# Evacuations and element-wise work taken from ScalarE to VectorE in a two-layer hybrid transformer

**Trace summary.** One profiled execution on the slowest core, in us unless ns is written; L12 is line 12 of the kernel. 1 busy time (PEld: TensorE's weight loads), 2 busy tenths in 40 slices (PEclk: granted clock), 3 DMA queues, 4 the chain that ended last, 5 costly groups with the idle time before them and its releaser, 6 DMA issues. The chain is left out here.

```text
span 22610.1 us, 168712 instructions; the slowest of 8 cores (21357.6 to 22610.1 us)
## 1 busy us (share of the span) xinstructions
PE 17552.0 (78%) x66436; PEld 6939.2 (31%) x66436; DVE 4594.6 (20%) x8196; ACT 4637.2 (21%) x5112; POOL 695.2 (3%) x937
## 2 busy tenths in 40 slices
PE   4444466568769998997996546559998998998999
PEld 1111111123323333443332213323433343343343
DVE  5444431111111111112111111121111112112111
ACT  2222388311111111111113340001111111111111
POOL 0000000011100000000000000000000000000000
PEclk7776655788888887888886666667887887887887
DMA  3222200599982322332333533172332332232233
GB/s 51 49 49 45 35 15 8 122 173 214 214 179 103 123 115 106 119 134 113 119 122 86 91 73 57 42 166 97 123 114 99 119 123 102 110 127 112 102 125 116
DMA packets 711139, 2368.08 MB, mean 105 GB/s; under 512 B 92784, under 2 KB 584848, under 8 KB 585952
## 3 DMA queue, kind: packets, MB, share of 16 engines
q0 software_dynamic: 500512, 478.16, 15.3%
q1 hardware_dynamic: 141888, 1140.90, 13.6%
q10 hardware_dynamic: 67968, 738.23, 8.4%
HBM read 2515.09 MB, written 318.77 MB: 125 GB/s over the span
## 5 line engine op out<-in xcount | busy, mean ns | idle before, releaser
L1220 PE MATMUL F_pg<-F_hf,F_cb 128*128 128x512 bf16 x16384 | 4392.9, 430 | 338.3 <-DMA F_cb<-wu 320.9
L1104 PE MATMUL F_pd<-F_cb,F_mid 128*128 128x512 bf16 x16384 | 4279.1, 431 | 208.6 <-DVE F_mid L1255 180.6
L1230 PE MATMUL F_pu<-F_hf,F_cb 128*128 128x512 bf16 x16384 | 4299.8, 423 | 0.0
L1246 ACT ACT_TABLE_LOAD x1024 | 1313.8, 1283 | 11703.4 <-PE F_pu L1230 8748.9
L1220 PEld LDWEIGHTS F_pg<-F_hf,F_cb 128*128 128x128 bf16 x16384 | 1732.9, 107 | 2823.0 <-issue 2436.0
L1104 PEld LDWEIGHTS F_pd<-F_cb,F_mid 128*128 128x128 bf16 x16384 | 1736.2, 107 | 2678.6 <-issue 2327.5
L1230 PEld LDWEIGHTS F_pu<-F_hf,F_cb 128*128 128x128 bf16 x16384 | 1716.0, 106 | 2375.9 <-issue 1944.5
L1253 DVE TENSOR_TENSOR F_m<-F_sbf,F_pu 128x512 bf16<-128x512 bf16 x1024 | 704.5, 688 | 7690.3 <-ACT F_sbf L1246 7690.3
L1124 DVE TENSOR_TENSOR F_xa<-F_xa,F_pd 128x512 f32<-128x512 f32 x1024 | 704.6, 688 | 3722.1 <-PE F_pd L1104 2729.1
L335 PE MATMUL a_b<-a_murs,g_on 1*128 1x512 bf16 x256 | 148.4, 580 | 990.2 <-DVE a_murs L315 831.6
L560 ACT ACT_TABLE_LOAD x640 | 821.1, 1283 | 234.5 <-PE a_s L547 225.2
(11 more groups left out here) (186 smaller groups left out, 9317.4 us busy)
## 6 DMA issues: line engine op xcount, KB each, us to landing
F_cb<-cwg SPq DMA_DIRECT2D x224, 2048.0 KB, 12.2
F_cb<-cwu ACTq DMA_DIRECT2D x224, 2048.0 KB, 12.4
F_cb<-cwd SPq DMA_DIRECT2D x112, 2048.0 KB, 10.7
F_cb<-cwd ACTq DMA_DIRECT2D x112, 2048.0 KB, 16.5
b_cb<-qkv POOLq DMA_DIRECT2D x192, 512.0 KB, 9.5
F_cb<-wg POOLq DMA_DIRECT2D x128, 512.0 KB, 26.6
F_cb<-wu POOLq DMA_DIRECT2D x128, 512.0 KB, 39.6
cwg<-F_cb SPq DMA_DIRECT2D x32, 2048.0 KB, 13.0
```

Of the source, the lines that this page charges most:

```text
L1104: ins = t.matmul(pdx[:, :], mid[:, fc * 512 + tc * 128: fc * 512 + (tc + 1) * 128], cbs[bi][:, fc * 512:(fc + 1) * 512], start=(fc == 0), ...
L1220: ins = t.matmul(pg[par][:, :], cbG[:, dc * 512 + fi * 128:dc * 512 + (fi + 1) * 128], h_fm[:, dc * 512:(dc + 1) * 512], start=(dc == 0), ...
L1230: ins = t.matmul(pu[par][:, :], cbU[:, dc * 512 + fi * 128:dc * 512 + (fi + 1) * 128], h_fm[:, dc * 512:(dc + 1) * 512], start=(dc == 0), ...
L1246: k.i("ac", sc.activation(sbf[:, :], pg[par][:, :], AF.Silu))
```

**Timings so far.**

- time before, median of 2 runs: 22803.2 us (22740.2 to 22866.1)
- profiled execution: its own time: 22611.7 us
- span of its slowest core (5), granted TensorE clock: 22610.1 us, 0.759
- span of its fastest core (0), granted TensorE clock: 21357.6 us, 0.798
- PE busy, share of the span: 17552.0 us, 78%
- VectorE busy, share of the span: 4594.6 us, 20%
- ScalarE busy, share of the span: 4637.2 us, 21%
- of it, table loads of silu (L1246): 1313.8 us, 1024 of 1283 ns
- TensorE's wait for ScalarE's V evacuation in B1 (L1411): 127.0 us

**Reference program.**

```python
def attn_a(h):                      # 16 heads of 128
    q, k, v = h @ Wq.T, h @ Wk.T, h @ Wv.T
    q = layer_norm(q * gamma + beta) * 128 ** -0.5    # per head
    k = layer_norm(k * gamma + beta)
    attn = where(tril, (q @ k.T) ** 2, 0)
    o = (attn @ v) / (attn.sum(-1)[..., None] + EPS)
    return o @ Wo.T
def ffn(h):                         # 8 experts, all used; 2 have a low-rank part
    w = router_weights(h, Wr, temperature)
    gate, up = h @ Wg[e], h @ Wu[e] # experts 0, 1: + (h @ Ga) @ Gb, + (h @ Ua) @ Ub
    mid = silu(gate) * up
    out = mid @ Wd[e]               # experts 0, 1: + (mid @ Da) @ Db
    return sum_e w[e] * out[e]
def attn_b(x):                      # one head of 2048, softmax
    xn = layer_norm(x) * gamma + beta
    q, k, v = split(xn @ qkv, 3)
    return softmax(causal(q @ k.T / sqrt(2048))) @ v @ o_proj + x
x = x + attn_a(layer_norm(x)); x = x + ffn(layer_norm(x))
x = x + attn_b(layer_norm(x)); x = x + ffn(layer_norm(x))
```

**Modification.** ScalarE's evacuations of PSUM and its squares are done by VectorE: the affine evacuation of B1's transposes, the scale, shift and square of A1's S1, the V evacuations in A1 and B1, and A2's squares (a scaled copy, then a product). ScalarE keeps the square roots, the router, the softmax's exponential and silu. In the FFN the work on a gate/up pair is split in two: VectorE copies gate and up from PSUM to SBUF as bf16 after each pair, and after each fourth pair ScalarE does four silus in one function and VectorE eight products. The routing weights (`pw`) are copied to SBUF as f32 once for each expert, and the second product reads this copy. Waits of TensorE follow the engine that now does the work.

```diff
 # emit_transpose_tile, affine (B1)
-                tgt = k.i("ac", sc.activation(
-                    hfm_write(dc), ps[:, 0:128],
-                    AF.Identity, scale=gs_fn(dc), bias=bb_fn(dc)))
+                tgt = k.i("dv", v.tensor_scalar(
+                    hfm_write(dc), ps[:, 0:128], gs_fn(dc), bb_fn(dc),
+                    ALU.mult, ALU.add))
 # phase_A1, S1
-                k.i("ac", sc.activation(esq[:, eo:eo + 512], pqs[par][:, :],
-                                        AF.Identity, scale=gam_a[:, 0:1],
-                                        bias=bet_a[:, 0:1]))
-                pipe[("e", n)] = k.cnt["ac"]
-                k.w(sc, "a", "ac")
-                k.i("ac", sc.activation(esq[:, eo + 512:eo + 1024],
-                                        esq[:, eo:eo + 512], AF.Square))
+                k.i("dv", v.tensor_scalar(esq[:, eo:eo + 512], pqs[par][:, :],
+                                          gam_a[:, 0:1], bet_a[:, 0:1],
+                                          ALU.mult, ALU.add))
+                pipe[("e", n)] = k.cnt["dv"]
+                k.w(v, "v", "dv")
+                k.i("dv", v.tensor_tensor(esq[:, eo + 512:eo + 1024],
+                                          esq[:, eo:eo + 512],
+                                          esq[:, eo:eo + 512], ALU.mult))
 # phase_A1, V (phase_B1 alike)
-                        k.i("ac", sc.activation(
+                        k.i("dv", v.tensor_copy(
                             V_tm[:, tcg * 2048 + cbg * 512:
                                  tcg * 2048 + (cbg + 1) * 512],
-                            pv[:, :], AF.Identity))
+                            pv[:, :]))
 # phase_A2, emit_sq
-                        k.i("ac", sc.activation(
-                            at[:, (j % 2) * 512:(j % 2 + 1) * 512],
-                            psc[j % 2][:, :], AF.Square, scale=QSCALE_A))
+                        k.i("dv", v.tensor_scalar(at2[:, sl], psc[j % 2][:, :],
+                                                  QSCALE_A, None, ALU.mult))
+                        k.w(v, "v", "dv")
+                        k.i("dv", v.tensor_tensor(at[:, sl], at2[:, sl],
+                                                  at2[:, sl], ALU.mult))
 # phase_FFN, once for each expert
+                    k.i("dv", v.tensor_copy(pw_sb[:, :], pw[:, :]))
 # phase_FFN, after each gate/up pair (_emit_gateup is now _emit_gu_mm)
-        k.i("ac", sc.activation(sbf[:, :], pg[par][:, :], AF.Silu))
...
-        k.i("dv", v.tensor_tensor(m1[:, :], sbf[:, :], pu[par][:, :], ALU.mult))
-        k.w(v, "v", "dv")
-        k.i("dv", v.tensor_tensor(mid[:, fc * 512:(fc + 1) * 512], m1[:, :],
-                                  pw[:, :], ALU.mult))
+        k.i("dv", v.tensor_copy(c1[:, fi * 512:(fi + 1) * 512], pg[par][:, :]))
+        k.w(v, "v", "dv")
+        k.i("dv", v.tensor_copy(c2[:, fi * 512:(fi + 1) * 512], pu[par][:, :]))
 # after each fourth pair
+def _emit_gu_tail(k, blk, cbg, c1, c2, pw_sb, mid, pw_cp, gu_state):
+    fis = list(range(4))
+
+    def _(sc):
+        for fi in fis:
+            fc = cbg * 4 + fi
+            k.w(sc, "a", "dv", gu_state[("cp", fc)])
+            k.i("ac", sc.activation(c1[:, fi * 512:(fi + 1) * 512],
+                                    c1[:, fi * 512:(fi + 1) * 512], AF.Silu))
+            gu_state[("silu", fc)] = k.cnt["ac"]
+    blk.scalar(_)
+
+    def _(v):
+        k.w(v, "v", "dv", pw_cp)
+        for fi in fis:
+            fc = cbg * 4 + fi
+            k.w(v, "v", "ac", gu_state[("silu", fc)])
+            k.i("dv", v.tensor_tensor(c2[:, fi * 512:(fi + 1) * 512],
+                                      c1[:, fi * 512:(fi + 1) * 512],
+                                      c2[:, fi * 512:(fi + 1) * 512], ALU.mult))
+            k.w(v, "v", "dv")
+            k.i("dv", v.tensor_tensor(mid[:, fc * 512:(fc + 1) * 512],
+                                      c2[:, fi * 512:(fi + 1) * 512],
+                                      pw_sb[:, :], ALU.mult))
+            gu_state[("crel", fi)] = k.cnt["dv"]
+    blk.vector(_)
```

More of the change, by code:

```diff
@@ L141, in emit_transpose_tile, with _ @@
             gs_fn, bb_fn = affine
-            def _(sc, dc=dc, bank=bank, ps=ps):
-                k.w(sc, "a", "pe")
-                tgt = k.i("ac", sc.activation(
-                    hfm_write(dc), ps[:, 0:128],
-                    AF.Identity, scale=gs_fn(dc), bias=bb_fn(dc)))
-                tp_state[bank] = ("ac", tgt)
-            blk.scalar(_)
+            def _(v, dc=dc, bank=bank, ps=ps):
+                k.w(v, "v", "pe")
+                tgt = k.i("dv", v.tensor_scalar(
+                    hfm_write(dc), ps[:, 0:128], gs_fn(dc), bb_fn(dc),
+                    ALU.mult, ALU.add))
+                tp_state[bank] = ("dv", tgt)
+            blk.vector(_)
 def load_cb_raw(k, blk, src4d, cb, buf, wsem):
@@ L222, in _ @@
                 if prev:
-                    k.w(t, "t", "ac", prev)
+                    k.w(t, "t", "dv", prev)
                 for dc in range(NDC):
@@ L236, in S1 @@
             eo = par * 1024
-            def _(sc):
-                k.w(sc, "a", "pe", pipe[("mm", n)])
+            def _(v):
+                k.w(v, "v", "pe", pipe[("mm", n)])
                 prev = pipe.get(("apply", n - 2))
                 if prev:
-                    k.w(sc, "a", "dv", prev)
-                k.i("ac", sc.activation(esq[:, eo:eo + 512], pqs[par][:, :],
-                                        AF.Identity, scale=gam_a[:, 0:1],
-                                        bias=bet_a[:, 0:1]))
-                pipe[("e", n)] = k.cnt["ac"]
-                k.w(sc, "a", "ac")
-                k.i("ac", sc.activation(esq[:, eo + 512:eo + 1024],
-                                        esq[:, eo:eo + 512], AF.Square))
-            blk.scalar(_)
-            pipe[("e2", n)] = k.cnt["ac"]
+                    k.w(v, "v", "dv", prev)
+                k.i("dv", v.tensor_scalar(esq[:, eo:eo + 512], pqs[par][:, :],
[6 more added lines that the diff above has]
+                                          esq[:, eo:eo + 512], ALU.mult))
+            blk.vector(_)
+            pipe[("e2", n)] = k.cnt["dv"]
         def S2(n, job):
@@ L257, in _ @@
             def _(t):
-                k.w(t, "t", "ac", pipe[("e2", n)])
+                k.w(t, "t", "dv", pipe[("e2", n)])
                 prev = pipe.get(("stfree", n - 1))
@@ L473, in phase_A1, with _ @@
                     mm_t = k.cnt["pe"]
-                    def _(sc, tcg=tcg, cbg=cbg, mm_t=mm_t):
-                        k.w(sc, "a", "pe", mm_t)
-                        k.i("ac", sc.activation(
+                    def _(v, tcg=tcg, cbg=cbg, mm_t=mm_t):
+                        k.w(v, "v", "pe", mm_t)
+                        k.i("dv", v.tensor_copy(
                             V_tm[:, tcg * 2048 + cbg * 512:
                                  tcg * 2048 + (cbg + 1) * 512],
-                            pv[:, :], AF.Identity))
-                    blk.scalar(_)
-                    pipe["v_evac"] = k.cnt["ac"]
+                            pv[:, :]))
+                    blk.vector(_)
+                    pipe["v_evac"] = k.cnt["dv"]
                 cbbuf[cbp].mark("pe", k.cnt["pe"])
@@ L492, in phase_A2 @@
         at = E(nc.sbuf_tensor("a2_at", [128, 1024], BF16))
+        at2 = E(nc.sbuf_tensor("a2_at2", [128, 1024], BF16))
         zi = E(nc.sbuf_tensor("a2_zi", [128, 512], F32))
@@ L555, in emit_sq, with _ @@
                 def emit_sq(j):
-                    def _(sc, j=j):
+                    def _(v, j=j):
                         if j >= 2:
-                            k.w(sc, "a", "pe", oz_pe[j - 2])
-                        k.w(sc, "a", "pe", sc_t[j])
-                        k.i("ac", sc.activation(
-                            at[:, (j % 2) * 512:(j % 2 + 1) * 512],
-                            psc[j % 2][:, :], AF.Square, scale=QSCALE_A))
[L563 to L566, removed]
+                            k.w(v, "v", "pe", oz_pe[j - 2])
+                        k.w(v, "v", "pe", sc_t[j])
+                        sl = slice((j % 2) * 512, (j % 2 + 1) * 512)
+                        k.i("dv", v.tensor_scalar(at2[:, sl], psc[j % 2][:, :],
[3 more added lines that the diff above has]
+                                                  at2[:, sl], ALU.mult))
+                        if j >= 4 * b:
                             mm = j - 4 * b
-                            k.w(v, "v", "ac", sq_done[j])
+                            k.w(v, "v", "dv")
                             k.i("dv", v.tensor_tensor(
-                                at[:, (j % 2) * 512:(j % 2 + 1) * 512],
-                                at[:, (j % 2) * 512:(j % 2 + 1) * 512],
+                                at[:, sl], at[:, sl],
                                 am[:, mm * 512:(mm + 1) * 512], ALU.mult))
-                            sq_done[j] = k.cnt["dv"]
-                            sq_sem[j] = "dv"
-                        blk.vector(_)
```

(92 more changed lines are left out.)

**Estimate beforehand.** FFN bound by TensorE's granted clock, attention by ScalarE's table reloads before evacuations; 255 + 150 + 330 + 75 - 205 = 605 us saved, giving 22,190 us, 8 in 10 between 21,750 and 22,500.

**Outcome.** Faster: a run takes 2.8% less time than it did.

The changed kernel takes 22,002.6 us (median of 12 executions, 21,411.6 to 22,165.3) against 22,672.1 us of the kernel before (10 executions, 22,212.3 to 22,866.1), 670 us less; the ratio is 0.9724 with a 95% interval of 0.963 to 0.9818. The kernel is quicker beyond the noise, but whether by more than 2% is not settled. The clock that TensorE is granted in the FFN stages differs between cores and executions by more than the change is worth (F2 took 6344 to 7495 us on the eight cores of one execution of the kernel before), so what follows compares stages, and FFN stages only where the granted level was the same.

What follows compares the result with a forecast made beforehand.

Steps and rivals of the forecast that it cites:

- A1: squares and V: Projections of attention A: VectorE squares itself instead of waiting for ScalarE, saving 255 us; V evacuations save about 75 us.
- A2: Scores of attention A: ScalarE's 1438 us become 1363 us on VectorE, 75 us less.
- B1: transposes and V: Projections of attention B: TensorE's waits for transposes shrink by some 330 us, for V evacuations by about 75 us.
- FFN, both stages: Expert ends: two copies and four tiles' products follow the last matmul; with weight-row copies, about 205 us lost over 64 passes.
- The reciprocal of each head: In the scores of attention A: 3.36 us per head, now in VectorE's same queue, within 64 x 5.5 us.
- The longer waits: End of each expert's gate and up part: TensorE waits about 6.8 us instead of 3.76, 3 us more in 64 passes.
- the copies of the weight row: FFN: copying each expert's routing weights, counted within the loss of about 205 us without a separate size.
- The strongest way to no gain: FFN stages: TensorE's granted clock falls by 0.02, taking back all the gain, 22,800 us; slower was given 0.04.

**Why the prediction was right.**

**The main cause.** The kernel before paid one table load of 1.28 us for each function given to ScalarE (the body of one `blk.scalar`), and each evacuation in A2 (the scores of attention A), in B1 (the projections of attention B) and in the V projections was a function of its own, with TensorE waiting behind it. The change takes ScalarE out of these chains: on core 5 A1 (the projections of attention A) lost 317 us, A2 156 and B1 429, and the FFN part of the change gave back about 200. That the reload is what counts in A2 and in B1's transposes, and not the engine, was shown by a kernel that left all work on ScalarE and only put the squares of a head for 512 queries, and the 16 evacuations of a transposed tile, into one function each: A2 fell from 1449 to 837 us, B1 from 1752 to 1433 us, and the kernel took 21,899.7 us beside 22,720.8 us of the kernel before. That is 821 us less, where the attention part of the change alone gained 706 on the same chip; the executions of the two overlap. In A2, VectorE is the slower choice once the reloads are gone (1293 against 837 us). For A1's scale and square, and for the V evacuations, no run took load and engine apart; there the load as the cause is argued from its 1.28 us. For V the numbers fit: TensorE's wait went from 127.0 to 56.6 us over 64 tiles, 1.10 us a tile, less than the load that went, and VectorE's copy is the slower one (692 against 597 ns).

The Trainium skill's page "ScalarE: Activation LUTs", section "What ACT_TABLE_LOAD costs", gives about 1283 ns for the load; this trace agrees (1283 ns in every group). The Trainium skill's page "ScalarE activation tables: per-element evaluation and per-set limits", section "Table sets in the compiler and the runtime", says that the loads are placed block by block; the counts agree, 640 loads for 640 squares in as many functions and 64 when there were 64.

**Term by term** (stages of core 5; FFN at full speed of the clock):

| term | predicted, us | measured, us |
|---|---|---|
| A1: squares and V | -255 - 75 = -330 | 2722.6 to 2405.7: -317 |
| A2 | -75 | 1449.1 to 1293.3: -156 |
| B1: transposes and V | -330 - 75 = -405 | 1752.3 to 1323.6: -429 |
| FFN, both stages | +205 | +88 + 112 = +200 |
| sum | -605 | -701 |
| time, medians | -605 | -670 |

**A1 and B1** were right in mechanism and, on core 5, within 10% in size; over the eight cores A1 lost 271 to 320 us and B1 394 to 483. The forecast took the wait for ScalarE's square and scale, less VectorE's own 1.2 us a slot, and all but VectorE's own share of the waits for evacuations. VectorE's wait for ScalarE's square in A1 went from 406.9 to 14.3 us, TensorE's wait in B1's transposes from 343.0 to 42.7 us, and its waits for a V evacuation in A1 from 127.0 to 56.6 us.

**A2** was right in sign and half the size. The forecast added up VectorE's time for a block of 128 keys (1.4 us, or 1.85 where it is masked) and for the end of each head with its reciprocal (5.5 us): 1363 us. By the starts of VectorE's instructions on core 5 of the changed kernel the 384 unmasked blocks took 1.28 us each on average (median 1.15), the masked ones 1.68 and the end of a head 5.7. So the block was sized too high, by 0.12 to 0.17 us, some 90 us over 640 blocks, and the end of a head about right. The forecast gave no working for its 1.4 us; VectorE's two instructions take 0.687 + 0.426 us, and it waits 52.9 and 67.8 us before them over the 640. VectorE waits only 47 us for the scores, so in the blocks TensorE hardly held it up: it was granted 0.73 of full speed in A2 instead of 0.56, and its matmuls for the output fell from 556 to 460 ns. The reciprocal of each head does stand in the way, as foreseen: 214.9 us busy and 99.3 us of waiting before it, in a stage of 1293 us.

**The FFN** was right in mechanism: two copies and the products of four tiles now follow the last gate/up matmul, and from it to the first down matmul it takes 6.3 us (6.8 predicted) instead of 3.76. That 205 us forecast meet 200 measured is partly luck. The longer waits are 163 us over the 64 passes (192 predicted), and the copies of the weight row, which the forecast also counted, cost at most 7 us in F2 (6355 us with them and VectorE's order put right, 6348 in the kernel before); the other 37 us, which I put down to TensorE's lower clock behind the longer waits, were not in the forecast. It is VectorE's order that costs this, not the two copies: with the products of the first three tiles put ahead of the last copies the wait went back to 3.81 us a pass and F2, on a core at full speed, from 6460 to 6355 us, where the kernel before takes 6348. With the FFN part alone the kernel took 22,977.3 us, 257 more than before.

**The strongest way to no gain**, a granted clock lower by 0.02, did not come: the slowest core of the profiled execution had 0.782, against 0.759 before, and on a chip where both kernels ran, the slowest cores had a median of 0.781 over eight executions of the changed kernel and 0.765 over eleven of the kernel before. But the clock does blur the sum, and that the end-to-end gain of 670 us lies so near to the 605 forecast is in part luck. With the attention part alone the stages lost 883 us on core 5 and the kernel only 706 us; on a second chip it lost 825 us. F2 took 6344 to 7495 us on the eight cores of one execution of the kernel before, with a granted clock of 0.95 on core 0 and 0.79 on core 5. Whether quicker attention stages make TensorE spend less of the FFN at full speed, or the executions merely differed, stays open. The forecast time, 22,190 us, is 187 us above the measured one; 131 of these are the kernel before, which took 22,803 us in the two runs the forecast started from and 22,672 beside the changed kernel.

**What to carry to other kernels.**

Count the table loads beside the activations: if there are as many loads as activations although all compute the same (640 for 640 squares here), the loads follow how the program is cut into `blk.scalar` bodies, and one body for several activations removes them without moving any work. Before work goes to another engine, try that first; here it left A2 at 837 us where it takes 1293 with VectorE. One body for several activations in A2 and B1, together with A1 and V on VectorE, was not run. And when work is batched on an in-order engine, look at what stands behind the last input: the products that were ready early must be queued ahead of the last copies, or the whole batch ends up on the path.

**What the hardware showed that I had not expected.**

The granted clock in A2 follows the gaps between the matmuls: 0.56 with ScalarE's reloads, 0.73 on VectorE and 0.90 with one load for a head. The three matmuls of each block get quicker as well (the output's from 556 to 460 to 407 ns); how much of A2's time that is worth was not taken apart.

A wait of some microseconds costs more than itself. Windows around the end of an expert in the changed kernel, core 0: the last gate/up matmuls, the wait, then three stretches of down matmuls; the clock is the third figure from the end.

```profile
20688.00:20691.00 3.00, 3.00 (x15) 1.18 (x12) 0.00 (x0) 0.00 (x0) 0.00 (x0) 1.00 0.00 0
20691.00:20698.00 7.00, 0.39 (x2) 0.14 (x2) 5.49 (x10) 0.63 (x1) 0.00 (x0) 0.86 0.84 314
20698.00:20702.00 4.00, 4.00 (x11) 1.45 (x10) 0.00 (x0) 0.00 (x0) 0.00 (x0) 0.50 1.01 428
20702.00:20706.00 4.00, 4.00 (x18) 1.69 (x17) 0.69 (x1) 0.00 (x0) 0.00 (x0) 0.90 1.02 438
20706.00:20712.00 6.00, 6.00 (x29) 2.74 (x28) 1.38 (x2) 0.00 (x0) 0.00 (x0) 1.00 0.25 107
```

TensorE ran at full speed, 2.4 GHz, before it fell idle; it comes back at 0.50, which is 1.2 GHz, and is at full speed only in the last of these stretches. Behind the shorter wait of the kernel before the dip is shorter, the first two stretches of down matmuls on core 0:

```profile
21288.00:21292.00 4.00, 4.00 (x12) 1.50 (x11) 0.00 (x0) 0.00 (x0) 0.00 (x0) 0.58 1.01 430
21292.00:21296.00 4.00, 4.00 (x21) 1.78 (x19) 0.69 (x1) 0.00 (x0) 0.00 (x0) 1.00 0.99 422
```

In F2 on core 0 the time at 0.5 grew from 629 to 772 us with the longer wait, and was 646 us with the products queued first. Of the 112 us that F2 lost there the longer waits are 32 x (6.3 - 3.76) = 81 us. The other 31 us are what is left; I put them down to the clock, since TensorE's busy time in F2 rose by 39 us (5722.9 to 5762.3), and all but 7 of the 112 went when the products were queued first.
